# The expert blocks' output product as three fp32r products, with both operands split for every block

**Trace summary.** One profiled execution on the slowest core, in us unless ns is written; L12 is line 12 of the kernel. 1 busy time (PEld: TensorE's weight loads), 2 busy tenths in 40 slices (PEclk: granted clock), 3 DMA queues, 4 the chain that ended last, 5 costly groups with the idle time before them and its releaser, 6 DMA issues.

```text
span 845.2 us, 19175 instructions
## 1 busy us (share of the span) xinstructions
PE 761.5 (90%) x5928; PEld 649.6 (77%) x5928; DVE 502.9 (59%) x2056; ACT 477.3 (56%) x1534; POOL 428.4 (51%) x674
## 2 busy tenths in 40 slices
PE   4689999999999999999999999966149999999994
PEld 3577888888988888888888888755137888888883
DVE  5697668577667667666757757774853333333331
ACT  1478876777777777777777776764232222222221
POOL 1366565664656655656556556552033444444552
PEclk9799999999999999999999999987559999999998
DMA  6433131212212313212212122574301323323230
GB/s 202 125 113 103 37 86 43 76 38 64 64 39 65 76 33 69 67 36 58 74 39 61 56 59 71 143 263 153 121 25 29 49 47 53 54 44 56 45 51 2
DMA packets 52851, 61.04 MB, mean 72 GB/s; under 512 B 10545, under 2 KB 45617, under 8 KB 52753
## 3 DMA queue, kind: packets, MB, share of 16 engines
q1 hardware_dynamic: 42640, 49.92, 20.9%
q0 software_dynamic: 7488, 9.36, 6.8%
q10 hardware_dynamic: 2624, 0.54, 0.3%
HBM read 26.21 MB, written 9.32 MB: 42 GB/s over the span
## 4 chain that ended last, share of the span: by engine, by line
PE 75%; DVE 12%; ACT 6%; issue 4%; DMA 1%; POOL 1%; SPq 0%; POOLq 0%; DVEq 0%; ACTq 0%
PE h L1452 13%; PE projected L386 10%; PE attn_out L535 10%; PE probsT L493 9%; PE yb L1471 8%; PE scores L480 8%; PE heads_out L513 5%; PE projected L407 3%; PE heads_out L516 2%; PE tg L1462 2%; ACT exps L608 2%; PE projected L363 2%; ACT exps L606 2%; DVE experts_w L1294 1%; PE tx L1444 1%
## 5 line engine op out<-in xcount | busy, mean ns | idle before, releaser
L916 POOL TENSOR_SCALAR probs<-exps,inv_sums 128x128 f32<-128x128 f32 x256 | 102.2, 399 | 222.1 <-DVE inv_sums L747 175.5
L615 ACT COPY pT<-probsT 128x384 f32<-128x384 f32 x256 | 121.8, 476 | 81.7 <-PE probsT L493 81.6
L493 PE MATMUL probsT<-identity,probs 128*128 128x128 f32 x768 | 132.0, 281 | 13.0 <-ACT pT L615 11.4
L606 ACT ACTIVATE exps<-masked,neg_max 128x128 f32<-128x128 f32 x256 | 102.8, 402 | 61.0 <-DVE neg_max L741 60.8
L608 ACT ACTIVATE exps<-masked,neg_max 128x256 f32<-128x256 f32 x256 | 127.1, 497 | 0.0
L917 POOL TENSOR_SCALAR probs<-exps,inv_sums 128x256 f32<-128x256 f32 x256 | 125.5, 490 | 0.0
L386 PE MATMUL projected<-xT_hi,w 128*128 128x256 f32 x512 | 113.9, 303 | 6.5 <-DVE k_sin L729 4.1
L1587 POOL DMA_INDIRECT out<-y,to_token x39 | 61.9, 1587 | 103.1 <-DVE y L1557 76.0
L1452 PE MATMUL h<-experts_w,xsT_hi 128*128 x312 | 109.6, 433 | 4.8 <-issue 3.5
L535 PE MATMUL attn_out<-w,oT_hi 128*128 128x256 f32 x512 | 108.5, 293 | 1.4 <-DVE oT_lo L752 1.4
L493 PEld LDWEIGHTS probsT<-identity,probs 128*128 128x128 f32 x768 | 88.4, 143 | 27.6 <-POOL probs L917 15.5
(11 more groups left out here) (149 smaller groups left out, 1572.5 us busy)
## 6 DMA issues: line engine op xcount, KB each, us to landing
qT<-rotated SPq DMA_DIRECT2D x256, 64.0 KB, 2.1
kT<-k_cos SPq DMA_DIRECT2D x64, 128.0 KB, 3.4
experts_w<-w_in SPq DMA_DIRECT2D x16, 512.0 KB, 5.7
raw<-w_attn SPq DMA_DIRECT2D x20, 256.0 KB, 3.0
experts_w_out<-w_out SPq DMA_DIRECT2D x8, 512.0 KB, 6.0
x_all<-x SPq DMA_DIRECT2D x1, 1792.0 KB, 10.6
out<-x_all SPq DMA_DIRECT2D x7, 256.0 KB, 2.3
xn_rows<-raw SPq DMA_DIRECT2D x7, 256.0 KB, 3.7
```

What stands on the lines that cost most here:

```text
L493: mm = nc.tensor.transpose(p_bank[:, at:at + P], probs[:, h, at:at + P], ident[:, :])
L606: nc.scalar.activation(exps[:, h, 0:P], masked[:, h, 0:P], ACT.Exp, bias=neg_max[:, h, 0:1], scale=-1.0, accum_out=sums[:, h, 0:1])
L615: nc.scalar.copy(pT[:, n % 2, h, :], p_bank[:, 0:3 * P]).then_inc(pT_done, 1)
L916: nc.gpsimd.tensor_scalar(probs[:, h, 0:P], exps[:, h, 0:P], inv_sums[:, h, 0:1], 1.0, ALU.mult, ALU.mult)
```

**Timings so far.**

- time, median of 3 runs: 844.24 us (841.01 to 845.23)
- span of the profiled execution: 845.2 us
- PE busy over the span: 761.5 us (90%)
- DVE, ACT, POOL busy: 502.9, 477.3, 428.4 us
- PE busy from 700 to 720 us: 20.00 of 20.00 us, granted clock 1.00
- DVE, ACT busy from 700 to 720 us: 6.84, 5.00 us
- first hidden product of block 1, of block 38 starts at: 634.76, 826.68 us
- gating product on DVE, 128x512: 692 ns, x39
- copy of transposed gated rows on ACT, 128x512: 581 ns
- high part of 1024 columns of expert weights on ACT (L1138): 1040 ns

**Computes.**

```python
x = x + attention(layernorm(x))
xn = layernorm(x)
w, idx = top_k(xn @ gate_kernel, 2)                 # softmax over the two
combine = sum(softmax(w) * one_hot(idx, 8))
h0, h1 = xn @ w0_kernel[e], xn @ w1_kernel[e]       # 256 x 512 each
inter = silu(h0) * h1
x = x + sum over e of combine[e] * (inter @ wo_kernel[e])   # 512 x 256 each, all fp32
```

**Modification.** The output product becomes gT_hi x second_hi + gT_hi x second_lo + gT_lo x second_hi, all fp32r, in one accumulation. For each block ACT reads the owner, copies the expert's 1024 columns of output weights to `second_hi`, and VectorE reads the owner too and subtracts to get `second_lo`. ACT's copy of the gated rows now gives `gT_hi`, and VectorE subtracts `gT_lo` from PSUM. The tiles `lane_hot` and `block_codes` move to memory that they share with the new tiles; their use is unchanged.

```diff
+    second_hi = sb("second_hi", [P, WO], F32R)
+    second_lo = sb("second_lo", [P, WO], F32R)
+    gT_hi = sb("gT_hi", [P, MLP], F32R)
+    gT_lo = sb("gT_lo", [P, MLP], F32R)
...
         def g_transposes(j):
             pe.wait_ge(gated_done, j + 1)
+            if j > 0:
+                pe.wait_ge(gT_lo_done, j)
...
-        def output(j, expert):
-            pe.wait_ge(gT_done, j + 1)
+        def output(j):
+            pe.wait_ge(gT_hi_done, j + 1)
+            pe.wait_ge(second_lo_done, j + 1)
             if j > 0:
                 pe.wait_ge(y_done, j)
-            for k in range(MT):
-                mm = nc.tensor.matmul(yb[:, 0:EMB], gT[:, k * P:(k + 1) * P], w_out[:, bass.ds(expert * WO + k * EMB, EMB)],
-                                      start=(k == 0), stop=(k == MT - 1))
+            n = 0
+            for g, part in ((gT_hi, second_hi), (gT_hi, second_lo), (gT_lo, second_hi)):
+                if n == 2 * MT:
+                    pe.wait_ge(gT_lo_done, j + 1)
+                for k in range(MT):
+                    mm = nc.tensor.matmul(yb[:, 0:EMB], g[:, k * P:(k + 1) * P], part[:, k * EMB:(k + 1) * EMB],
+                                          start=(n == 0), stop=(n == 3 * MT - 1))
+                    n += 1
             mm.then_inc(yb_ps, 1)
...
     def scalar(act):
         def g_copy(j):
             act.wait_ge(gT_ps, j + 1)
-            nc.scalar.copy(gT, tg[:, :]).then_inc(gT_done, 1)
+            nc.scalar.copy(gT_hi[:, :], tg[:, :]).then_inc(gT_hi_done, 1)
+
+        def split_hi(j):
+
+            if j > 0:
+                act.wait_ge(yb_ps, j)
+            expert = act.value_load(r["owners"][0:1, j:j + 1], min_val=0, max_val=EXPERTS - 1)
+            nc.scalar.copy(second_hi[:, :], w_out[:, bass.ds(expert * WO, WO)]).then_inc(second_hi_done, 1)

         x_copy(0)
+        act.wait_ge(xT_lo_done, 1)
+        act.wait_ge(r["w_out_in"], 16 * EXPERTS)
         for j in range(BLOCKS):
             if j > 0:
                 act.wait_ge(gated_done, j)
...
                 g_copy(j - 1)
             if j < LAST:
                 x_copy(j + 1)
+            split_hi(j)
         g_copy(LAST)
...
+        def g_lo(j):
+
+            dve.wait_ge(gT_hi_done, j + 1)
+            nc.vector.tensor_tensor(gT_lo[:, :], tg[:, :], gT_hi[:, :].bitcast(F32), ALU.subtract).then_inc(gT_lo_done, 1)
+
+        def split_lo(j):
+
+            expert = dve.value_load(r["owners"][0:1, j:j + 1], min_val=0, max_val=EXPERTS - 1)
+            dve.wait_ge(second_hi_done, j + 1)
+            nc.vector.tensor_tensor(second_lo[:, :], w_out[:, bass.ds(expert * WO, WO)], second_hi[:, :].bitcast(F32),
+                                    ALU.subtract).then_inc(second_lo_done, 1)
+
         x_lo(0)
         gate_rows(0)
         x_lo(1)
         for j in range(BLOCKS):
+            split_lo(j)
+            g_lo(j)
             if j < LAST:
                 gate_rows(j + 1)
```

More of the change, by code:

```diff
@@ L998, in route @@
     row_lane = sb("row_lane", [P, 2, TILES])
-    lane_hot = sb("lane_hot", [P, 2, TILES, P], BF16)
-    block_codes = sb("block_codes", [P, 2 * TILES, 2, BLOCKS], BF16)
     pair_of = sb("pair_of", [P, 3, BLOCKS])
@@ L1107, in tail_tensor @@
                 pe.wait_ge(lane_hot_done, 6)
-            mm = nc.tensor.matmul(r["pair_bank"][:, 0:2 * BLOCKS], lane_hot[:, c, tile, :],
-                                  block_codes[:, i, :, :].rearrange("p two b -> p (two b)"),
+            mm = nc.tensor.matmul(r["pair_bank"][:, 0:2 * BLOCKS], r["lane_hot"][:, c, tile, :],
+                                  r["block_codes"][:, i, :, :].rearrange("p two b -> p (two b)"),
                                   start=(i == 0), stop=(i == 2 * TILES - 1))
@@ L1156, in tail_scalar @@
         act.wait_ge(block_hot_done, 1)
-        nc.scalar.activation(block_codes[:, :, 1, :], block_codes[:, :, 1, :], ACT.Copy,
+        nc.scalar.activation(r["block_codes"][:, :, 1, :], r["block_codes"][:, :, 1, :], ACT.Copy,
                              scale=lane).then_inc(block_lane_done, 1)
@@ L1286, in lane_codes @@
             for i in (tiles[0], tiles[0] + n):
-                ins = nc.vector.tensor_tensor(lane_hot[:, c, i:i + n, :], lanes_line, spread(row_lane[:, c, i:i + n], P),
+                ins = nc.vector.tensor_tensor(r["lane_hot"][:, c, i:i + n, :], lanes_line, spread(row_lane[:, c, i:i + n], P),
                                               ALU.is_equal).then_inc(lane_hot_done, 1)
@@ L1338, in tail_vector @@
         blocks_line = starts[:, 0:BLOCKS, 0].rearrange("p (o b) -> p o b", o=1).to_broadcast([P, 2 * TILES, BLOCKS])
-        block_hot = block_codes[:, :, 1, :]
+        block_hot = r["block_codes"][:, :, 1, :]
         wait_own(dve, nc.vector.tensor_tensor(block_hot, blocks_line,
                                               spread(row_block[:, :, :].rearrange("p c t -> p (c t)"), BLOCKS), ALU.is_equal))
-        nc.vector.tensor_tensor(block_codes[:, :, 0, :], block_hot, spread(groups, BLOCKS),
+        nc.vector.tensor_tensor(r["block_codes"][:, :, 0, :], block_hot, spread(groups, BLOCKS),
                                 ALU.mult).then_inc(block_hot_done, 1)
@@ L1396, in sem @@
         return sems.enter_context(nc.semaphore(name))
+    second_hi = sb("second_hi", [P, WO], F32R)
+    second_lo = sb("second_lo", [P, WO], F32R)
+    gT_hi = sb("gT_hi", [P, MLP], F32R)
+    gT_lo = sb("gT_lo", [P, MLP], F32R)
+    spare = sb("spare", [P, 224])
     ew = r["ew"] = sb("experts_w", [P, EXPERTS, 2, WI], F32R)
@@ L1406, in experts @@
     ident = r["ident"]
-    gT, act_h, gated = r["raw"][:, 1, :], r["raw"][:, 2, :], r["raw"][:, 3, :]
+    act_h, gated = r["raw"][:, 2, :], r["raw"][:, 3, :]
     def bank(name):
@@ L1424, in experts @@
     gT_ps = sem("gT_ps")
-    gT_done = sem("gT_done")
+    gT_hi_done = sem("gT_hi_done")
+    gT_lo_done = sem("gT_lo_done")
+    second_hi_done = sem("second_hi_done")
+    second_lo_done = sem("second_lo_done")
     yb_ps = sem("yb_ps")
@@ L1484, in tensor @@
         x_transposes(1)
-        pe.wait_ge(r["w_out_in"], 16 * EXPERTS)
         for j in range(1, BLOCKS):
-            last, expert = owner(j - 1), owner(j)
+            expert = owner(j)
             pe.wait_ge(xT_lo_done, j + 1)
@@ L1496, in tensor @@
                 x_transposes(j + 1)
-            output(j - 1, last)
+            output(j - 1)
         g_transposes(LAST)
-        output(LAST, owner(LAST))
+        output(LAST)
     def scalar(act):
@@ L1642, in program @@
         with ExitStack() as ctx:
+            r["lane_hot"] = ctx.enter_context(nc.sbuf_tensor("lane_hot", [P, 2, TILES, P], BF16))
+            r["block_codes"] = ctx.enter_context(nc.sbuf_tensor("block_codes", [P, 2 * TILES, 2, BLOCKS], BF16))
             at = attention(nc, ctx, sems, t, r, rt)
```

**Predicted.** TensorE sets the pace before; after the change VectorE (5.01 us a block) and a two-block weight-split ring bound it, taken as 5.14. Gains of 1.9 us in 38 blocks and 0.3 at the tail give 842.0 us, range 837 to 850.

**After the run.** About level: a run takes 0.34% less time than it did.

| | before | after |
|---|---|---|
| median of 20 runs each | 844.0 us (839.9 to 846.3) | 839.8 us (836.2 to 846.1) |
| ratio | | 0.9966, 95% interval 0.995 to 0.9982 |
| span of the profiled execution | 845.2 us | 837.5 us |
| first hidden product of block 0, 1, 38 | 627.56, 634.76, 826.68 us | 624.70, 631.75, 818.00 us |
| blocks 1 to 37, each | 191.92 / 37 = 5.19 us | 186.25 / 37 = 5.03 us |

The change makes the kernel a little faster, by 0.3% (0.2 to 0.5%), or about 1.5 to 4 us. The two profiled executions differ by more, 7.7 us, and the table says where: 2.9 us lie ahead of the blocks, 0.15 us in block 0, 5.7 us in the 37 blocks that follow, and the end gives 1.0 us back. The 2.9 us are not the change's. The work ahead of the blocks is the same in all profiled kernels here, and block 0 starts anywhere from 621.4 to 627.6 us in them.

The account below looks back on a forecast made before the run.

Parts of the forecast that it names:

- 1.9 us in the blocks: Blocks: 38 blocks at 0.05 us less each, from 5.19 to 5.14 us a block.
- TensorE sets the pace at 5.19 us a block, and twelve products take 1.44: Block stage: TensorE bounds blocks; output product falls from 1.73 to 1.44 us, TensorE alone to about 4.89 us a block.
- VectorE stops it at 5.01 us a block: Hidden products, gating product, then low part of next rows on VectorE limit a block to 5.01 us.
- The further 0.2 us in one block of three: VectorE limit: in one block of three, some 0.2 us more than 5.01 us.
- gT_lo has room between the copy and gating, and barely fits: VectorE: gT_lo subtraction, about 0.69 us, fits between ACT copy's end at 710.44 and gating product at 711.19.
- The weight split makes a ring over two blocks; I take 5.14 us a block: Output product to next rows over two blocks: about 9.4 us plus register load; 5.14 us a block taken.
- ACT's register load: Weight-split ring's open term: 0.6 us gives 5.0 us a block, 0.95 gives 5.2; slower case 1.5 us, about 855 us.
- The tail gains 0.3 us: End of the kernel, after the blocks: 0.3 us gained.

**Why the prediction was right.**

The prediction gave 842.0 us with a range of 837 to 850, and the kernel took 839.8 us. The gain of 0.3% fell into "within 0.5%", to which it gave 0.35, not into its likeliest class, faster by more (0.38). The direction and the main cause held. Two terms were mis-sized, with opposite signs, and one condition wasn't seen. It added up 1.9 us in the blocks and 0.3 us at the end; the profiled executions have 0.15 us in block 0, 5.7 us in the blocks behind it and a loss of 1.0 us at the end. So it is in part luck that the time came this close.

**What caused the outcome.** The output product is 0.30 us shorter in every block (1.43 us for twelve fp32r products, 1.73 for the eight passes of fp32), and TensorE had set the pace. With the output weights divided only once, so that little else differs, the new product took 836.0 us and 5.01 us a block. The old one took 844.9 us and 5.18 us a block with the same single register load on TensorE, and 843.3 us and 5.19 with two, the block time of the kernel before. Of the 0.30 us the block keeps 0.18, since at 5.0 us a ring takes over: hidden products, gating on VectorE, the low part of the next rows on VectorE, next hidden product. The whole change with its weight split for every block gives 5.03 us a block, 5.7 us over 37 blocks, and loses 1.0 us at the end.

The Trainium skill, FP8 and Floating Point Precision, section TensorE Precision Notes, says that a true fp32 product takes four passes through the array (high and low parts crossed). This trace agrees: 1.73 us for four such products of 256 columns is 108 ns a pass, 256 columns at the 2.4 GHz of the granted clock 1.00. The three-product form does the crossing by hand and leaves out the low by low one; its twelve measured 119 ns each.

**"TensorE sets the pace at 5.19 us a block, and twelve products take 1.44."** Right: 1.43 measured, and with the old product and the weights divided once the block stayed at 5.18 to 5.19 us, with one register load on TensorE or two.

**"VectorE stops it at 5.01 us a block."** Right, and shown with the weight split taken out: 5.01 us, with gT_lo ending 0.04 us before gating can start. The further 0.2 us in one block of three was too pessimistic; in the kernel after about 7 of 37 blocks are longer than 5.05 us.

**"gT_lo has room between the copy and gating, and barely fits."** Right by itself. Behind the weight rest it starts 0.3 us after its data are ready and ends at 710.92, and gating starts at 710.84 where the last hidden pass ended at 710.60. The cost is small: gating starts 0.14 us later than with the weights divided once, and the instructions of a busy VectorE overlap and give about 0.15 us back. The weight split costs 0.03 us a block in all.

**"The weight split makes a ring over two blocks; I take 5.14 us a block."** This is the step that was off. The mis-sized term is ACT's register load: 5.14 us a block means 0.88 us for it, and it took 0.53. By the prediction's own sum, 9.4 us plus the load over two blocks, that gives 4.97 us, just under the 5.0 of gating and the next rows; with the load moved ahead of its wait the block stayed at 5.02 us. The prediction also missed that the split closes a shorter ring, in one block: output product, register load (0.53 us), weight copy (1.05), weight rest (1.22), next output product. It sums to 4.8 us and sets the pace only when it grows: with a second load on ACT, 5.40 us a block and 854.3 us. The block gained 0.15 us, not 0.05: 5.7 us in place of 1.9.

**"The tail gains 0.3 us."** Wrong in sign. In the last block no hidden product hides the weight split, and the last output product started 6.30 us after the block's second hidden product instead of 4.56. Of these 1.7 us the shorter product takes up 0.3, and 0.3 more the last scatter, which had waited for the one before it and no longer does; 1.0 us stays. That the split is hidden in the other blocks says nothing about the last one.

**What the prediction didn't see.** The change also drops one of two register loads that TensorE makes in every block, and it needs to. With that load put back into the changed kernel as it is, its value unused, the kernel took 848.9 us, slower than before, at 5.30 us a block. With the old product and the weights divided once a second load costs nothing (5.19 and 5.18 us a block with two and with one). What exposes it is the wait for gT_lo ahead of the last four output products. With the weights divided once, the new product and two loads (5.26 us a block, 844.9 us), that wait holds TensorE's instruction stream until 723.35 us in a block whose copy ended at 722.62, and both loads stand behind it; the hidden product's weights came 0.51 us after the rows were ready. With gT_hi read in place of gT_lo and that wait gone, two loads were free again, 5.01 us a block and 836.1 us. A late wait ahead of the product bears the same mark: with the old product put back, two loads and both splits kept, a block took 5.43 us and the kernel 854.5, and the hidden product's weights loaded 0.30 to 0.79 us after the rows were ready in every block. How much of that is the loads' and how much the weight split's ring, no run separates.

The Trainium skill, TensorE: Matmul & The Clock Gate, section Architectural detail, gives TensorE's queue 64 entries and says that it can pull weight loads ahead of products in flight. No run here shows the depth. The runs agree that TensorE runs ahead of its products: two register loads, about half a microsecond each by an estimate from ACT's 0.53, vanish behind a product of 1.4 or 1.7 us. They show too that a wait in the middle of the product takes away enough of that lead to expose the loads.

What stays open: the 836.0 us with the weights divided once and the 839.8 us with all splits differ by 3.8 us, of which the traces place 1.0 us in the blocks (37 times 0.03) and 1.4 us at the end (8.0 against 9.4 us from the last block's second hidden product to the last scatter). The rest is within what the timed runs of one kernel scatter, and wasn't separated.

**What to carry to other kernels.**

Before shortening the engine that sets the pace, sum the ring that comes next: here it stood at 5.0 us, and it decided how much of 0.30 us was kept. Here register loads were hidden only as long as the instruction stream was ahead of the engine: look for waits that end late in front of them, in the middle of the last product or ahead of it. A load placed before its wait instead of behind it let the next copy start 0.53 us earlier on ACT; on TensorE that wasn't tried. Price the last block of a pipeline apart from the others: work that is hidden in every other block can show there, as the 2.73 us did that TensorE idled for the weight rest.

**What was not expected of the hardware.**

A register load from SBUF took about 0.53 us on ACT: the copy behind it started 0.65 us after the output pass ended, and 0.12 us with the load made earlier; with a second load it started 1.19 us after (725.66 to 726.85). On TensorE an unused load cost 0.25 us a block behind a wait (5.26 against 5.01 us) and nothing where the stream had run ahead.

Consecutive instructions on VectorE overlapped by 0.07 to 0.09 us when the next one's data had been ready for 0.3 us or more (710.24 + 0.68 ends at 710.92, the next starts at 710.84). A busy VectorE so took 1.10 us from the start of gating to the end of the rows' low part, where it had taken 1.25 us in the block shown of the kernel before. There the rows' high part was ready only 0.16 us ahead of the end of gating, and the next instruction started 0.05 us after that end.
